# Layer 2's experts on Trainium2: one expert kept in a weights buffer, the others streamed through the second

**Profile.** How to read it: one execution, slowest core, us unless ns; L and a number is a source line. 1 busy time by engine, 2 the same in 40 slices (tenths; PEclk the granted TensorE clock), 3 DMA queues, 4 the chain that set the end, 5 groups by cost and what they waited for, 6 DMA issues and landing times. The chain is left out here.

```text
span 1881.1 us, 26279 instructions
## 1 busy us (share of the span) xinstructions
PE 1677.1 (89%) x8914; PEld 1017.7 (54%) x8915; DVE 804.3 (43%) x2070; ACT 483.9 (26%) x942; POOL 123.6 (7%) x188
## 2 busy tenths in 40 slices
PE   6888889999999798898999999998689999699973
PEld 3345554575456598885668656663123333265532
DVE  6665377721366664435444154331011111322554
ACT  2012224420120222222662154112123223221220
POOL 0011000000000003441000000000000000110000
PEclk9789999999999899998999899989889999789996
DMA  5131236100350458932000220266980996140000
GB/s 153 61 115 33 58 110 222 52 0 1 115 194 23 169 187 262 294 115 63 23 23 1 100 74 11 94 262 286 428 369 7 401 422 267 32 151 1 1 0 27
DMA packets 69387, 244.81 MB, mean 130 GB/s; under 512 B 13517, under 2 KB 17220, under 8 KB 61889
## 3 DMA queue, kind: packets, MB, share of 16 engines
q1 hardware_dynamic: 54763, 215.76, 30.7%
q0 software_dynamic: 14544, 28.01, 5.0%
HBM read 235.32 MB, written 8.39 MB: 130 GB/s over the span
## 5 line engine op out<-in xcount | busy, mean ns | idle before, releaser
L101 PE MATMUL psum<-ahead_arena 125*125 125x257 f32 (+2 forms) x720 | 218.5, 461 | 4.5 <-DVE ahead_W L2461 3.4
L101 PEld LDWEIGHTS psum<-ahead_arena 125*125 125x125 f32 (+1 forms) x720 | 131.1, 189 | 82.2 <-issue 66.3
L715 DVE TENSOR_SCALAR a0e_ring<-a0e_node,a0e_key 125x625 f16 x198 | 70.2, 390 | 72.0 <-PE psum L520 66.6
L101 PE MATMUL psum<-a_W,1_xn_turned 128*125 128x512 f32 x200 | 92.1, 611 | 1.2 <-DVE a_u L1346 1.2
L518 PE MATMUL psum<-a0e_ring,a0e_tables 125*128 x198 | 72.6, 421 | 20.9 <-DVE a0e_ring L715 12.8
L2804 PE MATMUL psum<-ahead_arena,ahead_W 128*32 128x256 f32 x960 | 80.1, 390 | 4.1 <-DMA ahead_arena<-in_L_ffn_W 4.1
L101 PE MATMUL psum<-a_W,a0l_H 128*125 128x512 f32 x190 | 82.1, 593 | 0.7 <-issue 0.7
L2784 PE MATMUL psum<-ahead_arena,ahead_W 128*32 128x256 f32 x960 | 62.6, 403 | 20.3 <-DVE ahead_W L3030 13.0
L3035 DVE COPY ahead_W<-psum 32x512 f32<-32x512 f32 x30 | 20.3, 678 | 134.9 <-PE psum L2791 134.9
L101 PE MATMUL psum<-e_xgT,e_W 128*128 128x156 f32 x512 | 73.3, 306 | 3.0 <-issue 3.0
L101 PEld LDWEIGHTS psum<-e_xgT,e_W 128*128 128x128 f32 x512 | 71.8, 198 | 3.8 <-issue 3.8
(11 more groups left out here) (639 smaller groups left out, 2873.6 us busy)
## 6 DMA issues: line engine op xcount, KB each, us to landing
ahead_arena<-in_L_ffn_W SPq DMA_DIRECT2D x56, 2048.0 KB, 17.9
e_W<-in_L_ffn_W SPq DMA_DIRECT2D x16, 2048.0 KB, 12.3
1_xn_turned<-half_shares SPq DMA_DIRECT2D x16, 256.0 KB, 9.0
a_stage<-in_L_gnn_W SPq DMA_DIRECT2D x8, 512.0 KB, 7.6
ahead_arena<-in_L_gnn_W SPq DMA_DIRECT2D x2, 2048.0 KB, 10.4
a_W<-in_L_gnn_W SPq DMA_DIRECT2D x3, 1024.0 KB, 5.3
a_qkv<-half_shares SPq DMA_DIRECT2D x11, 256.0 KB, 3.2
a_W<-in_L_ffn_w_down POOLq DMA_DIRECT2D x1, 2816.0 KB, 16.1
```

The costliest lines, as they stand in the source:

```text
L101: last = nc.tensor.matmul(bank[0:rows, at:at + cols], lhs, rhs, start=(n == 0), stop=(n == len(terms) - 1))
L715: nc.vector.tensor_scalar(ring[:, bass.ds(at, 1), 0:NODES].rearrange("p a n -> p (a n)"), node[:, :], key[:, k, bass.ds(t, 1)], None, ALU. ...
```

**Timings so far.**

| what | us |
|---|---|
| median of three runs | 1887.97 |
| profiled execution | 1882.88 |
| its span | 1881.1 |
| PE busy | 1677.1 (89%) |
| DVE busy | 804.3 (43%) |
| ACT busy | 483.9 (26%) |
| POOL busy | 123.6 (7%) |
| mean granted clock of PE | 0.939 |

**Computes.**

```python
x = x + _L2_ffn_ref(_layernorm(x), Wr, br, W1, b1, W2, b2)   # x [625, 512]
for d in range(4):                                           # the leaf of each row
    logits = xf @ Wr[off:off + cnt].T + br[off:off + cnt]
    leaf = leaf * 2 + (logits[leaf] > 0)
y = gelu(xf @ W1[leaf] + b1[leaf]) @ W2[leaf] + b2[leaf]     # W1 [16,512,2048], W2 [16,2048,512]
```

**Patch.** The expert with most rows (on a tie, the one with the lower number) is found on the chip, its rows are sorted behind those of all others, and its weights stay in buffer 1 (`HEAVY`) for the whole loop. The others ("light" experts) stream through buffer 0 (`OTHERS`). In the first loop of `both` turns, each light expert's slots are followed by one slot of the heavy expert; the last of these turns takes all that remain. `both` is the smaller of the heavy expert's slots and the number of light visits less one. A second loop, with a third copy of the slot's body, goes over the light experts that are left. There are no pairs, so no dummy.

```diff
-                sync.wait_ge(sem["scalar_filled"], for_scalar.nth(("h", 1, 1, TILES - 1)))
-                ahead.load_wa(sync, 1, 0, d["L2_ffn_W1"][1][:, 0, :])
...
-                    load_wa(sync, 1, 1, d["L2_ffn_W1"][1][:, 1, :])
-                    for a in range(2):
-                        load_wb(sync, 1, a, d["L2_ffn_W2"][1][:, a, :])
                     sync.wait_ge(sem["table_made"], 1)
-                    more = sync.value_load(tab_i[0:1, 4, 1:2], min_val=1, max_val=EXP2 // 2)
-                    with sync.Fori(0, more) as i:
-                        for b in range(2):
-                            e = field(sync, 0, i * 2 + (b + 2))
-                            end = field(sync, 3, i * 2 + (b + 1))
+                    e = heavy_expert(sync)
+                    for a in range(2):
+                        load_wa(sync, HEAVY, a, d["L2_ffn_W1"][bass.ds(e, 1), :, a, :].rearrange("a p n -> (a p) n"))
+                    for a in range(2):
+                        load_wb(sync, HEAVY, a, d["L2_ffn_W2"][bass.ds(e, 1), :, a, :].rearrange("a p n -> (a p) n"))
+                    _, visits = visits_of(sync)
+                    with sync.Fori(1, visits) as i:
+                        e = field(sync, 0, i)
+                        end = field(sync, 5, i)
+                        sync.wait_ge(sem["upper_hidden"], end)
+                        load_wa(sync, OTHERS, 0, d["L2_ffn_W1"][bass.ds(e, 1), :, 0, :].rearrange("a p n -> (a p) n"))
+                        sync.wait_ge(sem["lower_hidden"], end + 1)
+                        load_wa(sync, OTHERS, 1, d["L2_ffn_W1"][bass.ds(e, 1), :, 1, :].rearrange("a p n -> (a p) n"))
+                        sync.wait_ge(sem["summed"], end)
+                        for a in range(2):
+                            load_wb(sync, OTHERS, a, d["L2_ffn_W2"][bass.ds(e, 1), :, a, :].rearrange("a p n -> (a p) n"))
...
+                    pe.wait_ge(sem["scored"], 1)
+                    nc.tensor.matmul(small[0:EXP2, 464:464 + EXP2], score[:, 0:1].to_broadcast([EXP2, EXP2]),
+                                     c.ident[0:EXP2, 0:EXP2], start=True, stop=True).then_inc(sem["score_spread"], 1)
+                    pe.wait_ge(sem["heavy_known"], 1)
...
+                    with pe.Fori(0, both) as i:
+                        first, count, more = field(pe, 3, i), field(pe, 2, i), field(pe, 6, i)
+                        with pe.Fori(0, count) as j:
+                            slot(OTHERS, first + j, (i + 1) * 16)
+                        with pe.Fori(0, more) as j:
+                            slot(HEAVY, first + count + j, 16)
+                    with pe.Fori(both, visits) as i:
+                        first, count = field(pe, 3, i), field(pe, 2, i)
+                        with pe.Fori(0, count) as j:
+                            slot(OTHERS, first + j, (i + 1) * 16)
...
+                    act.wait_ge(sem["gap_filled"], 16)
...
+                    nc.vector.scalar_tensor_tensor(out=score[:, :], in0=V[:, 0:1], scalar=float(EXP2), in1=eid[:, :],
+                                                   op0=ALU.mult, op1=ALU.subtract).then_inc(sem["scored"], 1)
+                    step(nc.vector.tensor_scalar(tmp[:, :], V[:, 0:1], (SL - 1) / 2.0, 1.0 / SL, ALU.add, ALU.mult))
+                    step(nc.vector.tensor_scalar(tmp[:, :], tmp[:, :], ROUND, None, ALU.add))
+                    dve.wait_ge(sem["score_spread"], 1)
+                    step(nc.vector.tensor_reduce(peak[:, :], scores, AX.X, ALU.max))
...
+                    nc.vector.tensor_scalar(sooner[:, :], sooner[:, :], key[:, 0:1], None, ALU.is_gt).then_inc(
+                        sem["heavy_known"], 1)
...
+                    nc.vector.tensor_tensor(V[:, 2:3], V[:, 2:3], forced[:, :], ALU.max).then_inc(sem["sizes_made"], 1)
                     dve.wait_ge(sem["ranked"], 1)
...
+                    with dve.Fori(0, both) as i:
+                        first, count, more = field(dve, 3, i), field(dve, 2, i), field(dve, 6, i)
+                        e, start = field(dve, 0, i), field(dve, 1, i)
+                        with dve.Fori(0, count) as j:
+                            slot(first + j, start + j * SL, e)
+                        with dve.Fori(0, more) as j:
+                            slot(first + count + j, base + (i + j) * SL, heavy_e)
+                    with dve.Fori(both, visits) as i:
+                        first, count = field(dve, 3, i), field(dve, 2, i)
+                        e, start = field(dve, 0, i), field(dve, 1, i)
+                        with dve.Fori(0, count) as j:
+                            slot(first + j, start + j * SL, e)
...
+                    gp.dma_start(c.sorted_y[bass.ds(base, SL), :], part[0:SL, :]).then_inc(sem["gap_filled"], 16)
+                    gp.wait_ge(sem["gap_filled"], 16)
```

More of the change, by code:

```diff
@@ L2769, in _ @@
                     pe.wait_ge(sem["table_made"], 1)
-                    pairs = pairs_of(pe)
+                    both, visits = visits_of(pe)
                     pe.wait_ge(sem["sorted_freed"], 2 * CH)
                     pe.wait_ge(sem["constants_made"], 1 + QT)
[L2773 to L2831, removed]
@@ new lines, in _ @@
+                    with act.Fori(0, both) as i:
+                        first, count, more = field(act, 3, i), field(act, 2, i), field(act, 6, i)
+                        with act.Fori(0, count) as j:
+                            slot(first + j)
+                        with act.Fori(0, more) as j:
+                            slot(first + count + j)
+                    with act.Fori(both, visits) as i:
+                        first, count = field(act, 3, i), field(act, 2, i)
+                        with act.Fori(0, count) as j:
+                            slot(first + j)
@@ L3001, in _ @@
-                    dve.wait_ge(done.sem, done.up())
+                    tokens, number, light_slots, heavy_slots, heavy_tokens, heavy_id = [tot[:, n:n + 1] for n in range(6)]
+                    both_t, visits_t, slots_t, start_t, id_t = [tab[:, 4, n:n + 1] for n in range(5)]
+                    numbers = row[0:1, :]
+                    nc.vector.tensor_copy(visits_t, number)
+                    nc.vector.tensor_copy(id_t, heavy_id)
+                    nc.vector.tensor_scalar(start_t, heavy_tokens, -1.0, float(NODES), ALU.mult, ALU.add)
@@ new lines, in _ @@
+                    with gp.Fori(0, both) as i:
+                        first, count, more = field(gp, 3, i), field(gp, 2, i), field(gp, 6, i)
+                        start = field(gp, 1, i)
+                        with gp.Fori(0, count) as j:
+                            slot(first + j, start + j * SL)
+                        with gp.Fori(0, more) as j:
+                            slot(first + count + j, base + (i + j) * SL + SL)
+                    with gp.Fori(both, visits) as i:
+                        first, count = field(gp, 3, i), field(gp, 2, i)
+                        start = field(gp, 1, i)
+                        with gp.Fori(0, count) as j:
+                            slot(first + j, start + j * SL)
```

293 lines of the change are left out of this document (173 added, 120 removed).

**Estimate beforehand.** TensorE, busy 89% of the span, waits in layer 2's expert loop for DVE's token copy and weights. Loop 335.69 to 312.8 us, 22.9 less, minus 3.2 later start: 19.7 faster, median 1868.3; range 1862 to 1875, outer 1859 to 1880.

**Effect.** Faster: a run takes 1.2% less time than it did.

The changed kernel takes 1862.03 us (median of four runs, 1857.77 to 1870.24) against 1887.38 for the kernel before (four runs): ratio 0.988, 95% interval 0.9856 to 0.9903. That is 25.4 us faster by the medians; the forecast was 19.7 us and a median of 1868.3. Measured again later, beside runs of the kernel before, the difference of the medians was 18.4 us (1864.91 against 1883.32). The profiled execution took 1858.58 us with a span of 1856.8.

A forecast was written before the change was run, and what follows sets the result against it.

The forecast's parts named there:

- Start: Before the loop and in its first slot: 17 more small DVE instructions and a fifth field make PE start 3.2 us late.
- Light entries: Joint loop: entering a light expert costs 2.0 us, for five DVE fields and the back edge; eight such.
- Heavy entries: Joint loop: a step into the heavy expert needs no load, only register work, and costs 0.2 us; nine such.
- The joint loop is not bound by weights: Light slots start 21.1 us apart, DMA is busy 19.6 of them, nothing waits for weights, 1.9 us to spare.
- The end: Last two experts, one buffer exposed: transitions of 8.8 and 7.3 us plus 1 for PE's clock, together 17.1 us.
- Expert 13's entry: Behind the joint loop: entered with four DVE fields, costing 1.32 us.
- The dummy: The old loop's thirtieth slot, filling the open pair: without it 9.47 + 1.01 = 10.5 us are gone.
- Loop 312.8: Whole expert loop of layer 2: 312.8 us after the change, 335.69 before.
- Rival A: Joint loop: the single weight stream is not quite hidden; 10 us less gain, median 1879; chance 0.13.
- Rival B: First slot behind each change of body: an instruction fetch stalls PE's sequencer; slower, 1896 at 1.32 us each; chance 0.07.
- Rival C: Start hides more, heavy slots enter free, light ones at 1.32 us; about 1860; chance 0.12.
- Rival D: The change doesn't do what it says: another expert is kept or the dummy's slot stays (1879); chance 0.03.

The follow-up runs named there:

- e1: The kernel before without its dummy visit (slot and weight loads), pairs kept, last visit written out behind the loop; median 1878.2 us against 1883.9.
- e3: The changed kernel with register fields loaded later: at a light entry DVE loads three instead of five, PE and ACT two instead of three; median 1854.1 us.
- e5: The changed kernel, but all four loads of a light expert wait until its last slot is summed; median 1917.4 us.
- e4: The changed kernel with the last three light experts in both buffers by turns, their visits written out; median 1857.7 us.
- e2: The changed kernel with `both` set to 1, so the heavy expert's nine slots stand in one row behind expert 0; median 1926.9 us.
- e7: e6 with DVE's three waits ahead of the loop moved into the slot and PE's two left out; median 1843.8 us.
- e6: The changed kernel with the edits of e3 and e4 together; median 1841.1 us.

**Why the prediction was right, point by point.**

The forecast of 19.7 us met 21.5 from the router to the end, where the mechanism can be followed; the medians say 25.4 and, measured again, 18.4, because they carry what the other layers do from run to run (2.8 us ahead of the router in the profiled pair). The terms that were off by more than 0.1 account for the difference: the start costs 0.3 more and expert 13's entry 0.3 more than forecast, the heavy entries 1.4 less, the end 0.4 less, and the rest of the span is 0.6 shorter, for which nothing was forecast. Two of the terms came out well partly by luck, as said below.

- **Start, +3.2: measured +3.5.** Two rows of the chain answer to the earlier trace rows; everything stands 2.8 earlier here.

```profile
1250.43 0.22 DVE L3023 TENSOR_TENSOR r_leaf<-psum,e_oh 125x80 f32<-125x80 f32 x1
1251.56 8.28 PE L2782 MATMUL psum<-1_edges_from_to,1_xn_rows 125*128 125x313 f32 x20 [0.16 <-DVE 1_edges_from_to L3028]
```

  The sort begins 2.05 later in its stage (1252.31 less 1251.56 is 0.75, and the 2.8), where 2.5 was forecast; its first 20 matmuls take 8.28 instead of 7.51, 0.8 that I had left out, at a granted clock of 0.66 instead of 0.73 (7.94 in e1, where this part is the old one, so some of it is the run's); and the wait for DVE's fifth field makes PE's idle time 4.90 instead of 4.18, the 0.7 of the forecast. The first came out smaller than forecast and the second was missing, so that the sum is right is partly luck.
- **Light entries, 2.0: measured 2.0** (1292.18 to 1303.66 is 11.48, less 9.47). One field more on DVE and the back edge each time, as priced from the earlier trace rows; e3 took them away and the time went.
- **Heavy entries, 0.2: measured 0.04 or less.** Nine of them saved 1.4 of the forecast.
- **The joint loop is not bound by weights: right**, pair 21.1 forecast, 20.98 measured, slack 3.0 for 1.9 (e5). The prediction read the old loop's start a little wrong: six visits of one slot stand there, not seven, the seventh step is the first slot of expert 9; and of its "six weight-bound steps" two, 10.81 and 10.47 us, are plain entries, while four, 18.89, 19.74, 19.73 and 17.79, hold the waits. The sum of 97.43 and the 33.6 us lost stand all the same.
- **The end, 17.1: measured 16.7.** Steps 11.05, 15.64, 11.00, 16.11 and 10.23 us against five of 9.47. The waits sat where they were expected, in the first slots of experts 14 and 15, but with 4.7 and 5.8 us they were shorter than the 6 to 8 forecast. Two errors cancelled. Expert 14's transition cost 7.8 us, not 8.8: its first quarter landed after 8.1 us, not 9.2. Expert 15's cost 8.2, not 7.3, and 0.8 more in the slot behind it, because PE's clock fell: its last L2842 group took 2.92 us instead of 1.92.
- **Expert 13's entry, 1.32: measured 1.64.** DVE was idle 3.64 us ahead of its copy, and 3.57 and 3.55 ahead of those of 14 and 15, where four fields had cost 3.30 at most before. In e4, which writes 14's and 15's visits out, it is 3.01 and 3.00, so the turn of this loop costs DVE 0.6 where 0.3 had been read from the old one. Expert 13's, behind the end of the joint loop, is 3.56 in e4 too, and the runs do not show why.
- **The dummy, 10.5: measured 9.8** (e1).
- **Loop 312.8: measured 311.2.**
- **Rival A** (stream not hidden) fell by the missing waits in the joint loop. **Rival B** (a stall at each change of body) fell: nine changes into the heavy body cost 0.04 or less each, and those into a light expert are explained by DVE's fields. **Rival C** had the heavy entries right, which were free, and not the start and the light entries. **Rival D** fell: 29 copies, and nine heavy slots. Between 1270 and 1580 us the instruction queues moved four packets:

```profile
q8 instruction: 3, 0.05, 0.1%
q14 instruction: 1, 0.01, 0.0%
```

  The Trainium skill's page Runtime: NRT & Kernel Launch, section Instruction fetch mechanics, warns of taken branches out of the pages held; this trace shows no such stall in a loop of two slot bodies.

**What to carry to other kernels.**

Where one expert is far fuller than the others, its compute can cover the others' transfers: put one unit of it between any two loads (all of it in one row cost 62 us here, e2). Check first that the pair is longer than one load. Here it is 20.98 us against 19.6, but two slots alone are 18.94: it is the entry that hides the rest, and once the entry is shortened (19.80 in e3, with the first waits for weights in e7) there is little more to gain in a pair of single slots. Entries into the data-dependent loops here cost what the slowest engine loads into registers before its first useful instruction; load there only what that instruction needs. Where the cover runs out, go back to two buffers.

**What the runs showed of the hardware.**

The first slot's 32 matmuls of L2798 took 3.62 us after PE had been idle for 4.90, with a granted clock of 0.53 in that stretch, the lower of the two levels (1.2 GHz); in e6, after 3.45 us of idle time, the same 32 took 1.93 at 1.00 (2.4 GHz), and so they did in e7 after 1.08.

```profile
1280.98:1284.60 3.62, 3.62 (x36) 1.76 (x40) 0.00 (x0) 0.08 (x1) 0.00 (x0) 0.53 0.67 285
```
```profile
1281.30 1.93 PE L2802 MATMUL psum<-ahead_arena,ahead_W 128*32 128x256 f32 x32 [3.45 <-DVE ahead_W L3092]
```

In e6 the first pair is 19.89 us (1281.30 to 1301.19) against 22.68 (1280.98 to 1303.66), 2.8 less where every other pair is 1.2 less, so 1.6 us came through the clock, which I had not expected; e3 has the same 3.45 us of idle time and the same 1.93. The length of one idle stretch does not decide it alone: in the changed kernel, after waits of 0.74, 2.63 and 2.42 us in the first slot of expert 15, the L2842 group at 1560.13 took 2.92 instead of 1.92, with a granted clock of 0.63. What does decide it the runs do not show.

```profile
1560.13 2.92 PE L2842 MATMUL psum<-ahead_arena,ahead_W 128*32 128x512 f32 x16 [2.42 <-DMA ahead_arena<-in_L_ffn_W]
```
